# Attention kernel: the loops over heads and batches written out, and the next batch's rows transposed one row step earlier

## The edit

The Python loops replace the hardware loops (Fori) of all engines in the attention, so that the twelve inner passes and three outer passes stand one after another in each engine's program, with constants where loop registers were. LN_TURN goes from 20 to 19: the four units of transposes of the next batch's rows, with their high and low parts, follow row steps 19 to 22. The order of all other work is the same. The second half of the kernel (the experts) keeps its loops.

```diff
--- before.py
+++ after.py
@@ -75,7 +75,7 @@
            [[], [], [(PV, 3)], [], [(PV, 2)], [], [(PV, 1), (OUT, 0)], [(OUT, 1), (PV, 0), (OUT, 2), (OUT, 3)]]]
 
 
-    LN_STATS, LN_AGGR, LN_STD, LN_APPLY, LN_TURN = 0, 8, 9, 10, 20
+    LN_STATS, LN_AGGR, LN_STD, LN_APPLY, LN_TURN = 0, 8, 9, 10, 19
     SUM_START = 18
     FULL = 2
     FIRST = [(K, 0), (K, 1), (Q, 1), (Q, 0), (V, 0), (V, 1), (V, 2), (V, 3)]
@@ -216,13 +216,13 @@
         def stream(eng, head):
 
             def batch(b, last):
-                with eng.Fori(0, quads - 1) as i:
+                for i in range(quads - 1):
                     for j in range(4):
                         head(Place(j, b * quads + i, i * 4 + j, b, PLAIN))
                 for j in range(4):
                     head(Place(j, b * quads + (quads - 1), heads - 4 + j, b, last))
 
-            with eng.Fori(0, batches - 1) as b:
+            for b in range(batches - 1):
                 batch(b, LAST)
             batch(batches - 1, END)
 
@@ -258,7 +258,7 @@
 
                     sp.wait_ge(tr, b * (heads * UH + ULN) + ULN)
                     sp.dma_start(x[:], x_d[after]).then_inc(x_in, DMA)
-                with sp.Fori(0, quads - 1) as i:
+                for i in range(quads - 1):
                     body(b * quads + i, i, PLAIN)
                 body(b * quads + (quads - 1), quads - 1, LAST if after is not None else END)
 
@@ -266,7 +266,7 @@
                 sp.dma_start(acc_d[b], acc[:, b & 1]).then_inc(acc_out, DMA)
 
             sp.sem_inc(acc_out, DMA)
-            with sp.Fori(0, batches - 1) as b:
+            for b in range(batches - 1):
                 batch(b, b + 1)
             batch(batches - 1, None)
             sp.wait_ge(acc_out, DMA * (batches + 1))
```

## The program it belongs to

```python
x = x + layernorm(attn(layernorm(x)))       # attn as below
x = x + layernorm(experts(layernorm(x)))

q, k, v = (query @ w_z + b_z, split into 16 heads of 128, for z in q, k, v)
logits = einsum('bthd,bThd->bhtT', q, k) * rsqrt(128)
logits = logits - 1e10 * (1 - causal_mask)
weights = softmax(logits)
attn = einsum('bhtT,bThd->bthd', weights, v).reshape(B, T, 2048)
out = attn @ w_o + b_o
```

## Where the time went without the edit

| what | value |
|---|---|
| median of three runs | 2875.7 us (2872.3 to 2875.76) |
| the profiled execution's own time | 2873.22 us |
| its span | 2871.2 us |
| TensorE busy (PE) | 2737.8 us, 95% |
| VectorE busy (DVE) | 1866.8 us, 65% |
| ScalarE busy (ACT) | 1419.1 us, 49% |
| GpSimd busy (POOL) | 761.4 us, 27% |
| mean granted TensorE clock | 0.986 |
| instruction fetch, two DMA queues | 1.54 MB and 1.34 MB |

### Profiler output for the unedited kernel

The page is one execution under the profiler, slowest core; times in us unless marked ns, Lnnn a source line. Parts: engine busy times, 40 slices in busy tenths (PEclk is TensorE's granted clock), DMA queues, the critical chain, the costliest instruction groups (busy, mean ns, idle before and its releaser), DMA issues. The chain is left out here.

```text
span 2871.2 us, 52494 instructions
## 1 busy us (share of the span) xinstructions
PE 2737.8 (95%) x16110; PEld 2376.9 (83%) x16110; DVE 1866.8 (65%) x4333; ACT 1419.1 (49%) x2997; POOL 761.4 (27%) x920
## 2 busy tenths in 40 slices
PE   6999999999999999999999999995999999999998
PEld 6888988888888888989889888884788787787886
DVE  5766777666677666666767666664555555565565
ACT  4555555555555555555555555553343444343343
POOL 3333333333433323433333333334600000000000
PEclk9999999999999999999999999997999999999999
DMA  2000000100000010000000000003300000000000
GB/s 79 20 16 16 15 27 5 61 16 16 16 26 20 1 61 16 19 22 19 16 15 31 27 18 15 11 5 103 91 23 1 24 23 1 23 23 1 23 15 8
DMA packets 42195, 69.27 MB, mean 24 GB/s; under 512 B 3921, under 2 KB 19793, under 8 KB 41425
## 3 DMA queue, kind: packets, MB, share of 16 engines
q1 hardware_dynamic: 41936, 66.39, 7.3%
HBM read 57.98 MB, written 8.39 MB: 23 GB/s over the span
## 5 line engine op out<-in xcount | busy, mean ns | idle before, releaser
L296 POOL TENSOR_SCALAR prob<-prob,rtotal 128x1024 f32<-128x1024 f32 (+7 forms) x512 | 387.4, 757 | 1270.7 <-DVE rtotal L470 1270.7
L525 DVE TENSOR_TENSOR pTl<-ps_t,pTh 128x512 fp32r<-128x512 f32 (+3 forms) x768 | 407.6, 551 | 106.9 <-ACT pTh L399 90.8
L354 ACT ACTIVATE prob<-ps_s,least 128x1024 f32<-128x1024 f32 (+7 forms) x512 | 378.0, 738 | 109.8 <-DVE least L465 109.4
L465 DVE CUSTOM_DVE_ANT_0 ps_s<-ps_s,mask 128x1024 f32<-128x1024 f32 (+7 forms) x512 | 388.0, 758 | 25.8 <-PE ps_s L599 22.0
L399 ACT ACTIVATE pTh<-ps_t 128x512 fp32r<-128x512 f32 (+3 forms) x768 | 347.9, 490 | 71.4 <-PE ps_t L649 71.4
L649 PE MATMUL ps_t<-ident,prob 128*128 128x128 f32 x2304 | 346.8, 277 | 32.5 <-POOL prob L296 18.1
L611 PE MATMUL ps_w<-pTl,vh 128*128 128x256 f32 (+1 forms) x1280 | 359.3, 281 | 0.0
L611 PE MATMUL ps_w<-pTh,vh 128*128 128x256 f32 (+1 forms) x1280 | 353.4, 276 | 6.2 <-DVE pTl L525 5.9
L611 PE MATMUL ps_w<-pTh,vl 128*128 128x256 f32 (+1 forms) x1280 | 358.9, 280 | 0.0
L1039 DVE TENSOR_TENSOR hTl<-hid,hTh 128x512 fp32r<-128x512 f32 x178 | 138.2, 777 | 309.9 <-ACT hTh L917 309.9
L649 PEld LDWEIGHTS ps_t<-ident,prob 128*128 128x128 f32 x2304 | 260.0, 141 | 87.3 <-DVE pTl L525 41.6
(11 more groups left out here) (127 smaller groups left out, 5956.0 us busy)
## 6 DMA issues: line engine op xcount, KB each, us to landing
w_raw<-in_wqk SPq DMA_DIRECT2D x64, 256.0 KB, 3.2
e_raw<-in_moe SPq DMA_DIRECT2D x22, 384.0 KB, 3.1
wv_raw<-in_wv SPq DMA_DIRECT2D x32, 256.0 KB, 3.0
wo_raw<-in_wo SPq DMA_DIRECT2D x32, 256.0 KB, 2.7
attn<-projected SPq DMA_DIRECT2D x9, 512.0 KB, 4.2
res<-in_attn_query SPq DMA_DIRECT2D x9, 512.0 KB, 4.0
x<-in_attn_query SPq DMA_DIRECT2D x4, 1024.0 KB, 7.0
projected<-acc SPq DMA_DIRECT2D x4, 1024.0 KB, 4.8
```

The costliest lines, as they stand in the source:

```text
L296: pool.tensor_scalar(e, e, rtotal[:, r % 4:r % 4 + 1], 1.0, ALU.mult, ALU.mult).then_inc(prob_ok, 1)
L354: act.activation(prob[:, r % 4, 0:nb * n].rearrange("p (b n) -> p b n", b=nb), ps_s[:, r % 2, 0:nb, 0:n], ACT.Exp, bias=least[:, r % 4:r % ...
L465: dve.tensor_tensor_reduce(sc, sc, mask[:, T - nb * n:].rearrange("p (b n) -> p b n", b=nb), 1.0, HUGE, ALU.add, ALU.min, least[:, r % 4:r ...
L525: dve.tensor_tensor(lo, src, hi.bitcast(F32), ALU.subtract).then_inc(tr_lo, 1)
```

## Expected

TensorE was taken to bound the attention, so only its idle time could be won: 4.4 (inner edges) + 5.8 (outer edges) + 6.6 (turns) = 16.8 us off 2875.7 us, about 2859 us, range 2848 to 2871 us.

## On the chip

The kernel now needs 1.6% less time.

The changed kernel takes 2828.22 us (median of four runs, 2827.64 to 2829.54) against 2874.0 us before in the same runs: 45.8 us less, a ratio of 0.9843 with a 95% interval of 0.9826 to 0.986. The forecast was 2859 us, and its range ended at 2848 us. The direction was right and the size was not: nearly three times the forecast gain.

A forecast was written before the change was run, and what follows sets the result against it.

The forecast's parts named there:

- Only time in which TensorE stands still can be won: In the attention: TensorE is the busiest engine, so only its idle time, some 14 us in each batch, can be saved.
- The loops' edges: Where the attention's loops turn back: idle TensorE time goes, 4.4 us at inner and 5.8 us at outer loops.
- An inner edge: Where the inner loop turns back: TensorE loses 0.73 us waiting for pTl, six times in the first three batches, 4.4 us.
- An outer edge: Where the outer loop turns back: TensorE stands 2.86 us; counted as 2 x 2.9 = 5.8 us.
- the last batch loses nothing at its inner edges: In the last batch, outside the outer loop: no losses worth counting where the inner loop turns back.
- The turns: Turning of the next batch's rows, one row step earlier: net 2.2 us less idle TensorE, three times, 6.6 us.
- The 1.96 us idle time: Next head's transposes waiting for the fourth xTl: goes, since a step without a turn then lies between.
- The 1.45 us: Another TensorE idle time during the turning of the next batch's rows: probably goes in part.
- The strongest way to the other side: Straight code fetched anew: stalls of 0.73 us in some 28 further places cost 20 us, leaving about 2879 us.
- the straight last four heads of each batch showed no such idle time: Last quad of each batch, already straight code without idle of that kind: longer code should cost little to fetch.

## Looking back

### Why the prediction had the direction and missed the size

The forecast was 16.8 us off; 45.8 us came off. The main cause of the gain is the straight code: with the loops written out and the transposes of the next batch's rows (the turns) left where they were, the kernel takes 2836.13 us against 2873.28 us before, 37 of the 45.8 us. It acts in three ways: at the places where a loop turns back (its edges), in each head, and in the experts' part behind. A stretch below is the time of two heads, from the start of one output projection to the next.

- **"Only time in which TensorE stands still can be won."** This step failed, and with it a term of about 10.5 us was missing. Over the attention TensorE's idle time fell by 16.3 us (74.2 to 58.0 us), and the time that the profile counts as busy fell by 21.2 us (1892.9 to 1871.7 us) for the same matmuls. That the first number is near the forecast 16.8 us is partly luck, since the idle time in stretches without an edge rose by some 0.25 us each. In the loops each engine works out in registers what it waits for and where it reads; over two heads TensorE has 67 such instructions, and none in straight code. Stretches without an edge or turns take 58.94 us in the loops of the first three batches and 58.51 us in straight code. The difference comes in shifts of 0.1 to 0.2 us, mostly at the transposes. At one of them a register instruction of 0.09 us stands right before the transposes, which start 0.30 us behind the matmul ahead of them in the loop and 0.14 us in straight code; the record of that matmul lasts 0.28 us, so no idle time shows. With TensorE's loops alone put back such stretches take 58.79 us, with VectorE's alone 58.60 us, so most of it is TensorE's own. In the last batch, which stands in one loop and not in two, the same register instruction takes 0.04 us and the stretches 58.80 us. No run took away the register instructions and kept the loops, so that they account for all of it is argued from these places.
- **The loops' edges, forecast 10.2 us.** The places were right and the size too small: 15.2 us. An inner edge was priced at the 0.73 us that TensorE stands idle there; the stretch that holds it is 1.08 us longer, and the transposes at the edge themselves take 1.14 us in place of 0.92 us. With VectorE's loops alone put back an inner edge costs 1.07 us, and with TensorE's alone nothing: it is VectorE's stand behind its branch, as forecast, and the code fetched for the engines other than TensorE grows with it from 0.91 to 1.16 MB. An outer edge was priced at 2.86 us of idle TensorE and costs 4.37 us; TensorE's loops alone bring 4.5 and 4.8 us, with a fall of the clock behind each. That the last batch loses nothing at its inner edges was right (58.8 us with and without one).
- **The turns, forecast 6.6 us.** The 1.96 us idle time went, as forecast, and is worth 2.0 us a batch. The 1.45 us, which was to go in part, stayed in the main (1.36 us). What was missed is the clock: behind each of the three turnings the kernel before ran for 3.4 us at 1.2 GHz (at the first, TensorE had been busy for only 2.59 of 6 us shortly before), and the changed kernel never does in the attention. One such fall costs 1.6 us. The stretches with the turns are 3.9 us shorter, 11.7 us in all, of which about 0.3 us a stretch is the register work of the first point. The turns alone, with the loops kept, bring the kernel to 2864.51 us, 8.8 us less.
- **What the change doesn't touch was taken as unchanged.** The experts' part takes 8.0 us less. At its loop's edges TensorE had stood idle for 3.8 to 4.3 us, since a second pause of 2.8 to 3.3 us followed the branch while a second packet of its code was fetched. That pause is gone, TensorE now stands idle for 1.3 to 1.4 us, and the falls of the clock behind them went with it. The kernel before with nothing but 16 idle instructions ahead of that loop takes 2861.2 us, 12 us less, with the attention unchanged: it is enough that TensorE's loop in the experts starts at another place in the program, and the attention's longer code moves it. So this part of the gain is luck of the placement. It could have gone the other way: with TensorE's loops alone put back in the attention, the slow edges of the experts return.
- **The strongest way to the other side was longer code that stalls.** It did not come. In straight code the stretches without turns agree within 0.06 us (58.48 to 58.54), apart from the three in which the next batch's rows are normalised (60.18 to 60.47 us) and the last of all (56.12 us), which differ by their work. TensorE does fetch more, 2.26 MB of code in place of 1.54 MB, since in the loops it had found the inner loop's code at hand; the fetching costs it nothing that these stretches show. That the straight last four heads of each batch showed no such idle time was good evidence, and read rightly.

Not settled: why VectorE's loops alone make an outer edge dearer (6.3 and 6.6 us) than all loops together (4.4 us). The clock falls behind it in the first case and not in the second, which by the price at the turns is 1.6 us of the difference; the rest was not tried. TensorE's loops alone bring 0.28 us and VectorE's 0.09 us of the 0.43 us of each stretch; whether the rest belongs to ScalarE or GpSimd was not tried either.

### What to carry to other kernels

Price a hardware loop by the period of its passes against the same work written out, not by the idle times at its edge: the period also holds the register work and the falls of the clock, which the profile counts as busy time. Before trusting a small gain or loss, look at the loops that weren't changed; if their edges moved, a few idle instructions ahead of them tell how much of it is placement, and may be worth more than the change itself. Where TensorE has several idle times close together, removing one of them can also save the slow stretch behind it.

### What the runs showed of the hardware that was not expected

- The same branch back to the same body took TensorE 0.2 us at two places in the program and 3.4 to 3.6 us at two others, in one kernel with four copies of the loop. In the kernel before, the next instruction of VectorE's sequencer came 0.3 us behind the start of an inner loop's branch in the last batch, and 2.8 to 3.0 us behind it in the batches ahead.
- TensorE's inner loop of four heads, some 1680 instructions, was not fetched again at its passes in the kernel before (no packet on its instruction queue from 146.3 to 406.2 us); the other engines' queue moved 1.34 MB of code in that kernel and 0.91 MB in the changed one.
- Sixteen instructions that do no work made a kernel 12 us faster (ratio 0.9957, 0.9941 to 0.9974), by taking away a second pause of 2.8 to 3.3 us at each of three loop edges and the slower clock behind it.
- At a turning, nearly the same idle times did and did not bring a fall of the clock. With 1.35 to 1.38, 1.45 and 1.96 us it fell behind all three turnings of the kernel before; with 1.40, 1.37 and 1.96 us it fell behind one of three in the kernel with all loops written out, and behind one of three in the kernel with the outer loop alone written out. Whether the 0.1 us at the second idle time matters was not tried. The Trainium skill, "TensorE: Matmul & The Clock Gate", section "A second HAM failure mode: psum-queue depth-cycling", says of one kernel that short idle times, coming often between groups of matmuls, make the clock go down and up again. The trace agrees: no single idle time at a turning was over 1.96 us, and at the first turning of the kernel before the clock fell behind a stretch in which TensorE was busy for 2.59 of 6 us.
